# A gated recurrence's r * n plus input as one scan, and VectorE's small work in attention placed one piece per turn

## What was changed

In the recurrence, VectorE computed `r * (state product)` and then added the input product, in two instructions over 96 x 64 elements. Now both products lie side by side in PSUM, as pairs (state product, input product) in `ps_n`, and `r` lies in SBUF as pairs (0, r). One `tensor_tensor_scan` over 96 x 128 elements computes prev * data0 + data1 along the row, so each second element is r * (state product) + input. The candidate's input products are made for four steps at a time, in their own schedule; the split of the inputs and the gate's first matmuls move by a turn or so. In attention, the residual, the statistics, the normalization and the two copies of the transposes are issued one piece per turn in place of all in one turn; the transposes come 7 turns after the first normalization in place of 3; the preparation of the next image's queries and keys takes every other turn, and the next image's `add_keys` starts at turn 6 in place of 40. The new file defines the module-level attention constants, `Plan` and `images` twice; the second set is the one in force, and in it only the values shown differ.

```diff
-INPUTS = (1, 2, 2, 2, 3, 2, 0, 0)
-SPLITS = (3, 5, 6, 7)
-
-
-AT_HSUM, AT_HSIG, AT_HSILU, AT_ZSIG, AT_ZSILU, AT_GATED, AT_Y = 1, 2, (2, 3), 4, (4, 5), 6, 7
-AT_GATE_Z = (1, 2, 3)
+INPUTS = (0, 1, 1, 2, 2, 2, 0, 0)
+CANDIDATE_INPUTS = (1, 1, 1, 1, 1, 1, 2, 0)
+SPLITS = (4, 5, 6, 7)
+Q = 4
+
+
+AT_HSUM, AT_HSIG, AT_HSILU, AT_ZSIG, AT_ZSILU, AT_GATED, AT_Y = 1, 2, (2, 3), 3, (4, 5), 6, 7
+AT_GATE_Z = (1, 2)
...
+AT_ADD_KEYS = 6
+AT_QUERIES = 57
...
+AT_RESIDUAL = 9
+AT_MEAN, AT_VAR, AT_LN = 13, 16, 18
+AT_XHAT = (20, 31, 42, 53, 64)
+XH_HI, XH_LO, X2, XH_T, XH_COPY = 4, 5, 6, 7, 8
+FINISH = AT_XHAT[-1] + XH_COPY + 2
+PROLOGUE = AT_ADD_KEYS
...
-                    if AT_QUERIES <= i < AT_QUERIES + NC:
-                        high_queries(n, i - AT_QUERIES)
+                    for c in range(NC):
+                        if i == AT_QUERIES + 2 * c:
+                            high_queries(n, c)
...
-            def residual(b, j):
+            def residual(b, j, i):
 
                 n = len(tiles(j))
                 c = b * NC + j + 1
-                dve.wait_ge(sem("mlp2_ready"), c)
-                dve.reciprocal(rden[:, 0:n], ps_2[:, 0:n, D]).then_inc(sem("rden_done"), 1)
-                dve.wait_ge(sem("rden_done"), c)
-                for i, t in enumerate(tiles(j)):
+                if i == 0:
+                    dve.wait_ge(sem("mlp2_ready"), c)
+                    dve.reciprocal(rden[:, 0:n], ps_2[:, 0:n, D]).then_inc(sem("rden_done"), 1)
+                    dve.wait_ge(sem("rden_done"), c)
+                if i < n:
+                    t = tiles(j)[i]
                     last = dve.scalar_tensor_tensor(out=pre[:, t, :], in0=ps_2[:, i, 0:D], scalar=rden[:, i:i + 1],
                                                     in1=xp[:, t, :], op0=ALU.mult, op1=ALU.add)
-                last.then_inc(sem("pre_done"), 1)
-
-            def token_stats(b, j):
-                dve.wait_ge(sem("pre_done"), b * NC + j + 1)
-                for t in tiles(j):
-                    last = dve.bn_stats(stats[:, t, :], pre[:, t, :])
-                last.then_inc(sem("stats_done"), 1)
+                    if i == n - 1:
+                        last.then_inc(sem("pre_done"), 1)
+                    else:
+                        last.then_inc(sem("pre_part"), 1)
+
+            def token_stats(b, j, i):
+
+                n = len(tiles(j))
+                if i < n:
+                    if i == n - 1:
+                        dve.wait_ge(sem("pre_done"), b * NC + j + 1)
+                    else:
+                        dve.wait_ge(sem("pre_part"), b * (NT - NC) + j * (CT - 1) + i + 1)
+                    last = dve.bn_stats(stats[:, tiles(j)[i], :], pre[:, tiles(j)[i], :])
+                    if i == n - 1:
+                        last.then_inc(sem("stats_done"), 1)
...
+            def tail(b, j, m):
+
+                if AT_RESIDUAL <= m < AT_RESIDUAL + CT:
+                    residual(b, j, m - AT_RESIDUAL)
+                if AT_RESIDUAL < m <= AT_RESIDUAL + CT:
+                    token_stats(b, j, m - AT_RESIDUAL - 1)
+                if m == (AT_RESIDUAL + 3 if j == NC - 1 else AT_RESIDUAL + CT + 1):
+                    token_moments(b, j)
...
-                    if s == AT_XHAT[u]:
-                        if u == 0:
+                    if 0 <= s - AT_XHAT[u] < len(t):
+                        m = t[s - AT_XHAT[u]]
+                        if m == 0:
                             dve.wait_ge(sem("x2_free"), (b + 1) * 16)
-                        for m in t:
-                            last = dve.tensor_scalar(norm[:, m, :], pre[:, m, :], tok_mv[:, m, 0:1], rstd[:, m:m + 1],
-                                                     ALU.subtract, ALU.mult)
-                        last.then_inc(sem("xhat_done"), 1)
-                    elif s == AT_XHAT[u] + 2:
+                        last = dve.tensor_scalar(norm[:, m, :], pre[:, m, :], tok_mv[:, m, 0:1], rstd[:, m:m + 1],
+                                                 ALU.subtract, ALU.mult)
+                        if m == t[-1]:
+                            last.then_inc(sem("xhat_done"), 1)
...
-                    elif s == AT_XHAT[u] + 4:
+                    h = s - AT_XHAT[u] - XH_COPY
+                    if h in (0, 1):
...
-                    if s == AT_XHAT[u] + 3:
+                    if s == AT_XHAT[u] + XH_T:
...
-        r = [sb(f"r{c}", [D, C]) for c in range(CH)]
+        r = [sb(f"r{c}", [D, C, 2]) for c in range(CH)]
         z = [sb(f"z{c}", [D, C]) for c in range(CH)]
         zc = [sb(f"zc{c}", [D, C]) for c in range(CH)]
-        t1 = [sb(f"t1{c}", [D, C]) for c in range(CH)]
...
-        ps_nx = [[psum(f"ps_nx{c}{f}", [P, DK, TW, B]) for f in range(2)] for c in range(CH)]
-        ps_ns = [psum(f"ps_ns{c}", [P, BANK // B, B]) for c in range(CH)]
+        ps_n = [[psum(f"ps_n{c}{q}", [P, Q, C, 2]) for q in range(TW // Q)] for c in range(CH)]
...
-                act.activation(by_gru(r), ps_rz[c][f][0:D, 0, :, j, :], ACT.Sigmoid, scale=DOWN).then_inc(
+                act.activation(r[c][:, :, 1].rearrange("d (k b) -> d k b", k=DK), ps_rz[c][f][0:D, 0, :, j, :], ACT.Sigmoid, scale=DOWN).then_inc(
...
-                act.activation(by_gru(cand), ps_rz[c][f][0:D, 0, :, j, :], ACT.Tanh, scale=DOWN).then_inc(
+                act.activation(cand[c][:, :], ps_n[c][j // Q][0:D, j % Q, :, 1], ACT.Tanh, scale=DOWN).then_inc(
...
-                dve.tensor_tensor(by_gru(t1[c][:, :]), ps_ns[c][0:D, 0:DK, :], by_gru(r[c][:, :]),
-                                  ALU.mult).then_inc(sem(f"t1_done{c}"), 1)
-                dve.wait_ge(sem(f"t1_done{c}"), s + 1)
-                dve.tensor_tensor(ps_rz[c][f][0:D, 0, :, j, :], ps_nx[c][f][0:D, :, j, :], by_gru(t1[c][:, :]),
-                                  ALU.add).then_inc(sem(f"t2_done{c}"), 1)
+                pairs = ps_n[c][j // Q][0:D, j % Q, :, :].rearrange("d c e -> d (c e)")
+                dve.tensor_tensor_scan(out=pairs, data0=r[c][:, :, :].rearrange("d c e -> d (c e)"), data1=pairs,
+                                       initial=0.0, op0=ALU.mult, op1=ALU.add).then_inc(sem(f"t2_done{c}"), 1)
...
+            def candidate_input(c, f, q, k):
+
+                r, w = (c * DK + k) // 2, (c * DK + k) * G3 + 2
+                out = ps_n[c][q][:, :, k * B:(k + 1) * B, 1]
+                hi, lo = (x[r][f][:, q * Q:(q + 1) * Q, :] for x in (x_hi, x_lo))
+                pe.matmul(out, wx_hi[:, w, :], hi, start=(k == 0), stop=False, skip_group_check=True)
+                pe.matmul(out, wx_lo[:, w, :], hi, start=False, stop=False, skip_group_check=True)
+                pe.matmul(out, wx_hi[:, w, :], lo, start=False, stop=False, skip_group_check=True)
...
-                    out = ps_rz[c][f][:, g, k, j, :] if g < 2 else ps_ns[c][:, k, :]
+                    out = ps_rz[c][f][:, g, k, j, :] if g < 2 else ps_n[c][j // Q][:, j % Q, k * B:(k + 1) * B, 0]
                     w = (c * DK + k) * G3 + g
                     cols = slice(k * B, (k + 1) * B)
                     if part == "hi":
 
-                        pe.matmul(out, wh_hi[:, w, :], h_hi[c][:, cols], start=(g == 2 and k == 0), stop=False,
+                        pe.matmul(out, wh_hi[:, w, :], h_hi[c][:, cols], start=False, stop=False,
...
-                    for k, wz, h, n in parts[p * 2:p * 2 + 2]:
+                    for k, wz, h, n in parts[p * 3:p * 3 + 3]:
...
-                    ahead = [(g, k) for g in range(G3) for k in range(DK)] if not (last and f == 1) else []
+                    ahead = [(g, k) for g in range(2) for k in range(DK)] if not (last and f == 1) else []
                     for j in range(TW):
                         for c in range(CH):
                             state_products(c, i, f, j)
...
                                 for r in range(2):
 
                                     pe.wait_ge(sem(f"x_split{r}"), i * 4 + 2 * f + 4)
+                            for n in range(sum(CANDIDATE_INPUTS[:j]), sum(CANDIDATE_INPUTS[:j + 1])):
+                                if n < DK:
+                                    candidate_input(c, f, 1, n)
+                                elif ahead:
+                                    candidate_input(c, 1 - f, 0, n - DK)
```

More of the change, by code:

```diff
@@ L233, in before_in_bank_1, with images @@
         events += [(AT_XHAT[u] + 3, "xhT_done", -1, u) for u in range(XU)]
+        real = []
+        for at, name, image, k in events:
+            past = k < 0 or image < 0
+            if (first and past) or (tail and not past):
+                continue
+            real.append((at, name, image * NC + k + 1))
+        return max(e for e in real if e[0] < i)[1:]
+def images(engine, iteration):
+    for i in range(PROLOGUE, STEPS):
+        iteration(None, 0, i)
+    for i in range(STEPS):
+        iteration(0, 1, i)
+    with engine.Fori(1, B - 1) as b:
+        for i in range(STEPS):
+            iteration(b, b + 1, i)
+    for i in range(STEPS):
+        iteration(B - 1, None, i)
```

(160 more changed lines are left out.)

5 lines of the change are left out of this document (3 added, 2 removed), and 4 rows, old and new, of the table KEYS.

## What the kernel has to compute

```python
def _L0_conv_ref(x, Wp, bp, W1, b1, W2, b2):
    ...
    scores = jnp.einsum('bnd,bmd->bnm', xf, xf)
    attn = jax.nn.softmax(scores, axis=-1)
    out = jnp.einsum('bnm,bmd->bnd', attn, xf)
    out = jax.nn.relu(out @ W1 + b1) @ W2 + b2
    out = out.reshape(b, h, w, d) + x
    mean = jnp.mean(out, axis=(1, 2, 3), keepdims=True)
    var = jnp.var(out, axis=(1, 2, 3), keepdims=True)
    return (out - mean) * jax.lax.rsqrt(var + EPS)
...
def step(hprev, gxt):                     # one token of one GRU, hidden size h = 96
    gh = hprev @ whh.T + bhh
    r = jax.nn.sigmoid(gxt[:, :h] + gh[:, :h])
    z = jax.nn.sigmoid(gxt[:, h:2 * h] + gh[:, h:2 * h])
    n = jnp.tanh(gxt[:, 2 * h:] + r * gh[:, 2 * h:])
    hn = (1.0 - z) * n + z * hprev
    return (hn, hn)
```

## Baseline

| | before |
|---|---|
| device time, median of 3 runs | 8209.19 us (8204.2 to 8218.2) |
| profiled execution, its own time | 8205.16 us |
| its span | 8203.2 us |
| PE busy | 6680.2 us (81%) |
| DVE busy | 6000.3 us (73%) |
| ACT busy | 5042.4 us (61%) |
| POOL busy | 1933.4 us (24%) |
| PE, DVE busy in the first 3000 us (attention) | 2479.61 us, 2208.51 us |
| PE, DVE busy from 5700 to 8200 us (recurrence with gating) | 2234.03 us, 2028.36 us |

### Its profile

One profiled execution on the slowest core, in us unless ns is written; L12 is line 12 of the kernel. 1 busy time (PEld: TensorE's weight loads), 2 busy tenths in 40 slices (PEclk: granted clock), 3 DMA queues, 4 the chain that ended last, 5 costly groups with the idle time before them and its releaser, 6 DMA issues.

```text
span 8203.2 us, 284477 instructions
## 1 busy us (share of the span) xinstructions
PE 6680.2 (81%) x106306; PEld 5406.8 (66%) x106306; DVE 6000.3 (73%) x22162; ACT 5042.4 (61%) x17252; POOL 1933.4 (24%) x1709
## 2 busy tenths in 40 slices
PE   8888888888888857777777777778989989989988
PEld 5666655666665546666666666667777777777777
DVE  6777777777777746666666666667888888888887
ACT  6777777777777735555555555555565655655655
POOL 5666666666666600000000000000000000000000
PEclk9999999999999955555555555555555555555555
DMA  0111111211111110000000000001111111111111
GB/s 23 18 22 18 18 18 18 31 18 22 18 18 18 18 27 17 16 15 17 16 15 17 16 15 17 16 15 41 57 52 55 56 52 55 56 52 55 55 52 56
DMA packets 481061, 245.16 MB, mean 30 GB/s; under 512 B 317407, under 2 KB 451423, under 8 KB 479169
## 3 DMA queue, kind: packets, MB, share of 16 engines
q1 hardware_dynamic: 480804, 242.66, 12.9%
HBM read 143.48 MB, written 99.09 MB: 30 GB/s over the span
## 4 chain that ended last, share of the span: by engine, by line
PE 42%; ACT 10%; DVE 9%; issue 2%; DMA 0%; ACTq 0%; DVEq 0%
PE ps_rz L1262 10%; PE ps_rz L1266 7%; PE ps_rz L1264 6%; DVE new L1181 5%; DVE h_hi L1183 5%; ACT z L1118 4%; ACT cand L1123 4%; PE ps_g L1285 3%; PE ps_ns L1262 3%; PE ps_ns L1264 3%; PE ps_ns L1266 3%; PE ps_g L1304 2%; ACT zc L1120 2%; PE ps_rz L1250 1%; PE ps_rz L1251 1%
## 5 line engine op out<-in xcount | busy, mean ns | idle before, releaser
L1262 PE MATMUL ps_rz<-h_hi,wh_hi 97*128 97x16 f16 x18432 | 1584.7, 176 | 997.1 <-DVE h_hi L1183 938.8
L1262 PEld LDWEIGHTS ps_rz<-h_hi,wh_hi 97*128 97x128 f16 x18432 | 1214.3, 104 | 1572.6 <-DVE h_hi L1183 1557.2
L1264 PE MATMUL ps_rz<-h_hi,wh_lo 97*128 97x16 f16 x18432 | 1539.1, 174 | 0.0
L1105 ACT ACTIVATE hist<-state 96x64 f32<-96x64 f32 x2304 | 737.2, 320 | 1061.9 <-DVE state L1185 1061.9
L1170 DVE TENSOR_TENSOR t<-ps_ns,r 96x64 f32<-96x64 f32 x2304 | 508.2, 221 | 1021.4 <-ACT r L1115 1021.4
L1264 PEld LDWEIGHTS ps_rz<-h_hi,wh_lo 97*128 97x128 f16 x18432 | 1241.0, 105 | 0.0
L1266 PE MATMUL ps_rz<-h_lo,wh_hi 96*128 96x16 f16 x18432 | 1216.4, 176 | 0.0
L1262 PE MATMUL ps_ns<-h_hi,wh_hi 97*128 97x16 f16 x9216 | 1047.6, 174 | 0.0
L1264 PE MATMUL ps_ns<-h_hi,wh_lo 97*128 97x16 f16 x9216 | 1047.5, 174 | 0.0
L415 POOL TENSOR_TENSOR p_lo<-kept_full,p_hi 128x512 fp32r<-128x512 f32 x640 | 826.5, 1303 | 396.8 <-ACT p_hi L489 265.5
L1115 ACT ACTIVATE r<-ps_rz 96x64 f32<-96x64 f32 x2304 | 507.4, 220 | 610.4 <-PE ps_rz L1266 610.4
(11 more groups left out here) (167 smaller groups left out, 19467.2 us busy)
## 6 DMA issues: line engine op xcount, KB each, us to landing
state_scratch<-hist SPq DMA_DIRECT2D x288, 192.0 KB, 2.1
xw<-xhat_scratch SPq DMA_DIRECT2D x288, 96.0 KB, 1.9
h_fw<-state_scratch SPq DMA_DIRECT2D x144, 192.0 KB, 2.8
h_rv<-state_scratch SPq DMA_DIRECT2D x144, 192.0 KB, 2.7
xT<-in_xT SPq DMA_DIRECT2D x16, 864.0 KB, 15.5
x_raw<-in_x SPq DMA_DIRECT2D x16, 864.0 KB, 5.5
x_scratch<-norm SPq DMA_DIRECT2D x16, 864.0 KB, 4.8
xhat_scratch<-xhT SPq DMA_DIRECT2D x16, 864.0 KB, 14.8
```

Of the source, the lines that this page charges most:

```text
L1105: act.activation(hist[c][:, f, :, :, j], state[c][:, :].rearrange("d (k b) -> d k b", k=DK), ACT.Copy).then_inc(sem(f"hist_done{c}"), 1)
L1262: pe.matmul(out, wh_hi[:, w, :], h_hi[c][:, cols], start=(g == 2 and k == 0), stop=False, skip_group_check=True)
L1264: pe.matmul(out, wh_lo[:, w, :], h_hi[c][:, cols], start=False, stop=False, skip_group_check=True)
```

## Forecast, written ahead of the run

The prediction took the recurrence to be bound by one step's chain, repeated 2304 times, with VectorE's clumps holding TensorE up in attention. Sum: 8209 - 115 - 60 = 8034 us; it predicted 8035 us, range 7930 to 8190 us.

## On the chip

The kernel now needs 0.95% less time.

| | before | after |
|---|---|---|
| device time, median of 4 runs | 8213.69 us (8204.2 to 8225.33) | 8135.75 us (8132.05 to 8139.97) |
| ratio, 95% interval | | 0.9905 (0.9887 to 0.9922) |
| span of the profiled execution | 8203.2 us | 8138.0 us |
| PE busy | 6680.2 us | 7038.1 us |
| DVE busy | 6000.3 us | 5949.3 us |

The kernel is 78 us faster. The last two lines divide the time by stage: the recurrence went from 8177.9 - 2972.7 = 5205.2 us to 8112.7 - 3027.6 = 5085.1 us, 120 us less, and the attention stage ends 55 us later.

What follows compares the result with a forecast made beforehand.

Steps and rivals of the forecast that it cites:

- The first term: Recurrence, link from the product r * n to the tanh: 0.05 us less a step, 2304 x 0.05 = 115 us.
- the second: Attention, TensorE's waits on VectorE's clumps: 60 us less, counted from some 110 and 55 us over 16 images.
- either rate of the scan: Recurrence, scan of 128: 0.29 us at one element a beat, 0.42 us at half that rate.
- the slower of the two rates: Recurrence, scan of 128 at half an element a beat: 0.42 us, tanh 0.06 us earlier.
- the cap's 115 us: Recurrence: ScalarE's z complement keeps the tanh from starting before about 4503.27, so at most 0.05 us a step, 115 us.
- the two limits: Recurrence, tanh's earliest start: 0.06 us earlier by the half-rate scan, 0.05 us by ScalarE's z complement.
- The fear that the scan would be slow on its pairs in PSUM: Recurrence: scan takes 0.55 us in place of 0.42, costing 160 us; about 8310 us in all; chance of slower 0.13.
- As many columns as before and fit TensorE's gap: Recurrence, moved input products: same number of columns, fitting TensorE's gap; no cost priced.
- Later transposes take most of the first [wait] away: Attention, TensorE's wait for the normalized output's low part: some 110 us over 16 images, most of it removed.
- the 165 us of waits: Attention, TensorE's waits over 16 images: some 110 us for the normalized output's low part, 55 for rows of maxima.
- The rows of maxima's 55 us: Attention, TensorE's wait for the rows of maxima: 41.4 us in about 12 images, some 55 us over 16.

## Review

### Why the prediction was wrong

The prediction was 8035 us, with 115 us less from the recurrence and 60 us less from attention. The time fell to 8135.75 us. The first term came out about right, in part by luck; the second had the wrong sign.

- **The recurrence's gain: the size right, the limit not.** The sum priced 0.05 us in each of 2304 steps, 115 us, and held that at either rate of the scan the tanh would be stopped by the z complement (1 - z) that ScalarE works on just before. The new scan takes 425 ns, the tanh starts 0.46 us after its start where it came 0.52 us after the multiply's, and a step fell from 2.26 to 2.20 us. But it is the scan that the tanh waits for: it starts 33 to 34 ns behind the scan's end in all 2304 steps, while its distance from the z complement varies from 112 to 475 ns. The scan runs at the slower of the two rates that the sum allowed for, and by that rate the gain was 59 ns a step (from 517 to 458 ns, start of the first VectorE operation to the tanh), some 135 us; about 11 us of it are lost again, as the next point tells. That the cap's 115 us meet the measured 110 to 125 us is luck: the two limits lie within 0.01 us of each other, and no run has a faster scan that would show the cap at work. (The 0.12 us by which ScalarE follows itself stands in no row shown ahead; in the trace before, the z complement starts 120 to 121 ns after z.) With the recurrence changed alone the kernel took 8103.39 us against 8218.64 us, and by the traces the stage took 120 to 125 us less. The fear that the scan would be slow on its pairs in PSUM did not come true.
- **"As many columns as before and fit TensorE's gap": right for the chain in most steps, wrong as a count of TensorE's time.** The candidate's input products write every second column, and a product of 64 such columns takes TensorE as long as one of 128 adjacent ones. PE busy rose by 358 us, 304 of it in the recurrence; the 54 in attention have another cause, below. In the first half the gap had room. In the second, where gating runs too, two steps in eight (280 in all) take 2.24 instead of 2.20 us. They are the two in which the change puts three of the gate's products, where the kernel before had two in each of three steps; together with the spaced columns these end only after the new state is there. That is 0.04 us x 280, about 11 us; no run tells the two causes apart.
- **"Later transposes take most of the first [wait] away": true by itself, and the step that failed.** The first wait is TensorE's for the low part of the normalized output, 110 of the 165 us of waits that the sum counted on. It fell from 110.4 to 16.5 us over the attention stage. But the sum looked only at what the transposes wait for and not at who waits for them. They lie in a PSUM bank that the MLP and the rows of maxima use too. Now three to seven turns later, and with the two copies out of the bank in two turns instead of one, three of the five groups are still in it when its next user comes: TensorE waited 119.6 us for the copies before the rows of maxima and 18.7 us before the MLP, 138.3 us in all and more than the 93.9 us saved. Waits for GpSimd's `p_lo` fell by 34 us and for `part_max` by 17 us, and TensorE's idle time in attention was 513.2 us before and 514.0 us after.
- **The rows of maxima's 55 us: did not move.** TensorE waited 53.6 us for them before and 52.1 us after.
- **The clock was left out of the sum.** TensorE's busy time in attention rose from 2459.5 to 2513.6 us for the same instructions; with idle time unchanged that is the whole of the stage's 54.9 us in the traces (another run of the old attention had 2476.4 us, so 37 to 54 us). The granted clock was 0.92 in place of 0.94 on the mean: it was at its lower level, 1.2 GHz, in 70 stretches with 381 us of TensorE's work, against 49 to 54 stretches with 290 to 332 us in the old attention. The two longest waits for the copies in each image, 5.0 and 3.1 us, each stand right ahead of such a stretch.

The main cause of the measured gain is the recurrence's shorter step, 110 us by the ratio. It is 78 us and no more because attention lost 32 us (45 to 55 us by the traces) where a gain was forecast, and what ate that gain is the meeting of the transposes' copies with the next users of their bank. Moving three of the five groups of transposes 3 to 7 turns earlier, one constant and no other edit, took the kernel to 8073.48 us from 8135.75 us, and cut TensorE's idle time in attention from 514.0 to 451.4 us and its busy time by 9 us. The 28 to 45 us of busy time that remain above the old attention are the lower clock. Making such meetings in the old, clumped attention cost 82 us (8185.23 against 8103.39 us), most of it by the lower clock. With the meetings gone, the single pieces are worth 65 us: put back into clumps in the same schedule, the kernel took 8138.76 us. Against the old attention, the whole rearrangement without the meetings brings 30 us (8073.48 against 8103.39 us), half of what was forecast.

What stays open: with the meetings gone the granted clock did not return. TensorE was busy for 2504.6 us at a mean of 0.91, against 2459.5 to 2476.4 us in the old attention, with less idle time in all. It was not the single pieces, since in clumps busy time was longer still (2534.6 us), nor the spacing of the queries (2517.4 us in a row). The trace shows where it is lost: again 70 stretches at the lower level, and now 14 of them follow a wait of 3.9 us for the rows of maxima, one in almost every image, and 14 a wait of 2.3 to 2.5 us for `p_lo`, neither of which the old attention has at that length. Which edit makes these two waits long was not found. The earlier additions to the keys and the last rows of maxima, moved from turn 60 to 61, were not tried by themselves.

### What to carry to other kernels

When work that holds a shared buffer is moved, list the next user of that buffer for every instance, by turn, and not only what the moved work waits for: a delay that frees one wait can stand right ahead of the next user. Splitting clumps paid here only once none of the pieces was the last holder of something that the bottleneck wanted in that turn. A wait of the bottleneck can cost more than its own length, as the clock is lower behind it. For a chain of small operations, price the link from start to start and look at what the next engine is doing then. Where two limits come out within 0.01 us of each other, as here, compare both distances over all steps: the one that stays constant is the one that binds.

### What the runs showed of the hardware

A matmul whose output skips every second float32 of PSUM takes as long as one of twice its columns. TensorE's timeline in the changed kernel, at a granted clock of 0.50 (L1442 to L1444: 64 spaced columns; L1433 to L1435: 128 adjacent ones):

```profile
4501.36 0.35 PE L1443 MATMUL ps_n<-x_hi,wx_lo 97*128 97x64 f16 x1
4501.46 0.35 PE L1444 MATMUL ps_n<-x_lo,wx_hi 97*128 97x64 f16 x1
4501.57 0.35 PE L1433 MATMUL ps_rz<-x_hi,wx_hi 97*128 97x128 f16 x1
4501.71 0.31 PE L1434 MATMUL ps_rz<-x_hi,wx_lo 97*128 97x128 f16 x1
4501.82 0.31 PE L1435 MATMUL ps_rz<-x_lo,wx_hi 97*128 97x128 f16 x1
4501.93 0.31 PE L1433 MATMUL ps_rz<-x_hi,wx_hi 97*128 97x128 f16 x1
```

Both kinds start 0.10 to 0.11 us apart. The Trainium skill, "PSUM — Partial Sum Buffer", section "Specifications (TRN2)", lists 8-byte cachelines and says that a non-contiguous access pattern slows matmuls; the trace agrees, at half the columns in the same time. Where the gap is full, it shows; a step with gating in the changed kernel, from the new state to the next products:

```profile
7002.32 0.22 DVE L1366 TENSOR_TENSOR h_hi<-new,kept 96x64 f16<-96x64 f32 x1
7002.41 0.42 PE L1496 MATMUL ps_g<-xg,wz_hi 96*96 96x256 f16 x1
...
7002.63 0.22 PE L1454 MATMUL ps_rz<-h_hi,wh_hi 97*128 97x16 f16 x1
```

The gate's last product starts 0.09 us after the state's instruction, and the next step's first product follows 0.31 us after it, where an empty gap gives 0.27 us (4502.26 to 4502.53 in the step without gating).

In attention one of VectorE's normalizations of 128 x 96 took 1.34 us, another 0.32 us, in the same kernel; GpSimd's subtraction beside them is the first line:

```profile
1070.13 1.29 POOL L588 TENSOR_TENSOR p_lo<-prob,p_hi 128x512 fp32r<-128x512 f32 x1 [0.57 <-ACT p_hi L662]
...
1070.15 1.34 DVE L882 TENSOR_SCALAR norm<-pre,tok_mv,rstd 128x96 f32<-128x96 f32 x1
...
1074.51 0.32 DVE L882 TENSOR_SCALAR norm<-pre,tok_mv,rstd 128x96 f32<-128x96 f32 x1
```

The long one runs beside GpSimd's subtraction and ends within 0.1 us of it; the short one starts while GpSimd is idle. It is so throughout: of the changed kernel's 288 normalizations, the 202 that start while GpSimd subtracts take 815 ns on the mean, the other 86 take 328 ns. Single pieces meet it more often: 140 of 288 start so before the change, 202 after, 195 with the transposes moved, and 151 when that schedule is in clumps again. The mean of a normalization was 557 ns before, 670 ns after, and 838 ns with the transposes moved.
